# Head selectors and router logits with their weights in halves of 64 tokens

### What does this kernel compute?

```
def _L0_attn_ref(x, Wq, Wk, Wv, Wa, ba, Wo, gamma, beta):
    ...
    k = heads(xn @ Wk)
    ...
    knorm = jnp.linalg.norm(k, axis=-1, keepdims=True)
    k = k / jnp.maximum(knorm, NORM_EPS)

    def step(S, inp):
        q_t, k_t, v_t, a_t = inp
        S = a_t[..., None] * S + k_t[..., None] * v_t[..., None, :]
        o_t = jnp.einsum('bhji,bhj->bhi', S, q_t)
        return (S, o_t)
    ...
def _L0_ffn_ref(hidden_states, gate_w, w_gate, w_up, w_down, sw_gate, sw_up, sw_down):
    ...
    logits = x.astype(jnp.float32) @ gate_w.astype(jnp.float32).T
    scores = jax.nn.softmax(logits, axis=-1)
    topk_w, topk_i = jax.lax.top_k(scores, K)
    ...
```

### What was edited?

Each product of a head selector and of the logits, 128 tokens as weights, becomes two products with 64 tokens as weights each. The outputs go to partitions 0 to 63 and 64 to 127 of the same bank, which are the two halves of the array's columns; CB is 64, P is 128.

```
                             for t in range(NT):
-                                last = nc.tensor.matmul(bank[:, t * E:(t + 1) * E], XT2[:, t * P:(t + 1) * P], GW[:, :], start=True, stop=True)
+                                for b in range(0, P, CB):
+                                    last = nc.tensor.matmul(bank[b:b + CB, t * E:(t + 1) * E], XT2[:, t * P + b:t * P + b + CB], GW[:, :], start=True, stop=True)
                         elif kind == "s":
                             pe.wait_ge(s.k_squared, g * NP_ + n + 1)
                             for t in range(NT):
-                                last = nc.tensor.matmul(bank[:, t * 2:t * 2 + 2], KSQ[:, n % 2, t * P:(t + 1) * P], SELH[:, :], start=True, stop=True)
+                                for b in range(0, P, CB):
+                                    last = nc.tensor.matmul(bank[b:b + CB, t * 2:t * 2 + 2], KSQ[:, n % 2, t * P + b:t * P + b + CB], SELH[:, :], start=True, stop=True)
```

### What does the profiler show before the change?

How to read it: one execution, slowest core, us unless ns; L and a number is a source line. 1 busy time by engine, 2 the same in 40 slices (tenths; PEclk the granted TensorE clock), 3 DMA queues, 4 the chain that set the end, 5 groups by cost and what they waited for, 6 DMA issues and landing times. The chain is left out here.

```text
span 1301.1 us, 48914 instructions
## 1 busy us (share of the span) xinstructions
PE 1262.8 (97%) x20656; PEld 1029.0 (79%) x20656; DVE 994.7 (76%) x2139; ACT 830.2 (64%) x1533; POOL 875.6 (67%) x948
## 2 busy tenths in 40 slices
PE   6899999999999999999999979999999999999998
PEld 4788888888888888888888867777777777777776
DVE  4888788888888988888888767687666666666665
ACT  4566657667767666765766745666666666666664
POOL 5476577568558557756856875677777776777775
PEclk8999999999999999999999979999999999999999
DMA  8000000000000000000000000000000000000000
GB/s 234 30 4 4 3 4 4 3 4 3 4 4 3 4 4 4 4 3 4 4 4 3 4 3 1 1 9 9 9 13 13 9 9 9 9 9 9 9 9 17
DMA packets 18121, 15.78 MB, mean 12 GB/s; under 512 B 2816, under 2 KB 15472, under 8 KB 17904
## 3 DMA queue, kind: packets, MB, share of 16 engines
q1 hardware_dynamic: 17904, 12.65, 3.4%
HBM read 8.45 MB, written 4.19 MB: 10 GB/s over the span
## 5 line engine op out<-in xcount | busy, mean ns | idle before, releaser
L1439 POOL TENSOR_TENSOR HGL<-HG,HGH 128x512 fp32r<-128x512 f32 x222 | 287.9, 1300 | 146.3 <-ACT HGH L1372 144.7
L1040 DVE TENSOR_TENSOR Z<-Z,TT 128x512 f32<-128x512 f32 x384 | 269.7, 744 | 33.5 <-PE L L758 23.6
L1476 DVE TENSOR_TENSOR TU<-SG,U 128x512 f32<-128x512 f32 x176 | 120.1, 683 | 126.4 <-ACT SG L1416 63.5
L1416 ACT ACTIVATE SG<-G 128x512 f32<-128x512 f32 x224 | 133.3, 595 | 110.0 <-PE G L329 109.8
L1372 ACT ACTIVATE HGH<-HG 128x512 fp32r<-128x512 f32 x224 | 140.6, 627 | 37.4 <-DVE HG L1480 33.9
L1480 DVE TENSOR_TENSOR HG<-TU,C 128x512 f32<-128x512 f32 x176 | 120.9, 687 | 6.1
L755 PEld LDWEIGHTS L<-Z 64*64 64x64 f32 x6144 | 100.9, 135 | 24.2 <-DVE Z L1040 18.6
L965 POOL TENSOR_TENSOR Z<-Z,AL 128x512 f32<-128x512 f32 x64 | 90.2, 1419 | 43.3 <-ACT Z L849 24.4
L839 ACT ACTIVATE Z<-PJ 128x512 f32<-128x512 f32 x64 | 38.4, 601 | 126.8 <-PE PJ L329 126.8
L755 PE MATMUL L<-Z 64*64 64x32 f32 x6144 | 111.8, 221 | 3.6 <-DVE Z L1040 3.3
L1065 DVE COPY_PREDICATED AC<-MASK,L 128x512 f32<-128x512 uint32 x128 | 110.0, 859 | 0.0
(11 more groups left out here) (204 smaller groups left out, 3193.0 us busy)
## 6 DMA issues: line engine op xcount, KB each, us to landing
out<-X SPq DMA_DIRECT2D x15, 256.0 KB, 2.3
GUR<-in_L_ffn_w_gate SPq DMA_DIRECT2D x1, 704.0 KB, 16.6
GUR<-in_L_ffn_w_up SPq DMA_DIRECT2D x1, 704.0 KB, 6.8
WD<-in_L_ffn_w_down SPq DMA_DIRECT2D x1, 704.0 KB, 4.9
X<-in_L_attn_x SPq DMA_DIRECT2D x2, 256.0 KB, 3.3
Z<-in_L_attn_Wk SPq DMA_DIRECT2D x1, 256.0 KB, 3.0
Z<-in_L_attn_Wa SPq DMA_DIRECT2D x1, 256.0 KB, 3.8
Z<-in_L_attn_Wq SPq DMA_DIRECT2D x1, 256.0 KB, 4.0
```

The lines of the kernel that those rows point to most:

```text
L1040: nc.vector.tensor_tensor(z, z, run, ALU.mult).then_inc(s.up, 1)
L1416: nc.scalar.activation(SG[0:rows, n % 2, :], G[n % 2][0:rows, :], ACT.Silu).then_inc(s.silu_done, 1)
L1439: nc.gpsimd.tensor_tensor(HGL[0:rows, n % RING, :], HG[0:rows, n % RING, :], HGH[0:rows, n % RING, :].bitcast(F32), ALU.subtract).then_inc ...
L1476: nc.vector.tensor_tensor(TU[:, n % 2, :], SG[:, n % 2, :], U[n % 2][:, :], ALU.mult).then_inc(s.tu_done, 1)
```

### How long did it take before?

| | before |
|---|---|
| time, median of three | 1302.58 us |
| the profiled execution: its own time / its span | 1302.86 us / 1301.1 us |
| TensorE matmuls (PE): busy, recorded | 1262.8 us (97%), 20,656 |
| TensorE weight loads (PEld): busy | 1029.0 us (79%) |
| VectorE (DVE) busy | 994.7 us (76%) |
| ScalarE (ACT) busy | 830.2 us (64%) |
| GpSimd (POOL) busy | 875.6 us (67%) |
| head selectors, L714: first and last start, recorded | 19.8 and 734.7 us, x512 |

### What was predicted before the run?

TensorE, never visibly idle, and VectorE, nearly as full, were taken to pace the attention stage in turns. 79 x 0.32 = 25 us, times 0.55, gives 14 us; 1302.6 - 14 = 1288.6, predicted 1288.5 us, range 1274 to 1301 us.

### Did it help?

The kernel needs nearly the same time, 0.28% less.

| | before | after |
|---|---|---|
| time, median of 22 runs each | 1303.22 us | 1299.62 us |
| ratio | | 0.9972, 95% interval 0.9964 to 0.9981 |
| the profiled execution: its own time / its span | 1302.86 / 1301.1 us | 1305.49 / 1303.7 us |
| PE busy, 100 to 700 us | 597.2 us | 587.6 us |
| period of a group of 512 tokens, groups 2 to 14 | 46.69 us | 46.59 us |

The kernel became faster by 0.28%, 3.6 us. The forecast was a gain of 14 us, and 1299.62 us lies inside its range of 1274 to 1301 us; the size was four times too large. The profiled execution after is the slowest of its 22: its mean granted clock was 0.986, and the six runs with a mean of 0.995 or more took 1297.2 to 1297.5 us.

The account below looks back on a forecast made before the run.

Parts of the forecast that it names:

- The price of an item: Head selectors and logits in the attention stage: an item goes from 0.85 to 0.53 us, 0.32 us less, 25 us over 79.
- The feared case: Loads into the two halves do not overlap: an item takes 1.7 us, kernel 1336 us; slower by over 0.2%: 0.06.
- Items without gain at level 2: VectorE runs without a gap at level 3, so a shorter head selector at level 2 only lets TensorE wait.
- The failed step: Attention stage: a bit over half of the items, two or three in five, lie on the path: 25 x 0.55 = 14 us.

### Why was the prediction right in direction and four times too large?

The kernel became faster by 3.6 us (ratio 0.9972, 0.9964 to 0.9981) where 14 us were forecast. The main cause of so small a gain: TensorE, though 97% busy, was not what most of the shortened items ended on. In each group of 512 tokens five items were shortened. Three of them lie beside ScalarE's emptying of a PSUM bank, and what the other two save is in large part taken back one step later: at level 3 of the first half by a chain on GpSimd and ScalarE, at level 5 of the second half by ScalarE and VectorE. With three quarters of the work of all these items left out, twice what the halves save, the kernel still took 1297.4 us, 0.48% less than before.

**The price of an item: right.** It said that an item of 0.85 us would become one of 0.53 us, since products with 64 tokens as weights on alternating halves took 33 ns each elsewhere in the trace. It became 0.56 to 0.57 us. The Trainium skill's page "TensorEngine Tiling (Array Packing)", section "Key Properties", says that different tiles of the array load weights and multiply in parallel; the trace agrees. The feared case, in which halves do not overlap and the kernel takes 1336 us, did not come.

**The term that was left out.** Behind a projection, which uses the whole array, the item of halves starts 0.32 us after the last product's start, where an item of whole tiles started after 0.23 us. So 0.09 us of about 0.32 go in three items of a group: the one at level 3 of the first half, where it counts (0.24 us saved instead of 0.32), and the two at level 2, which bring nothing anyway. The fourth item behind a projection, at level 5 of the second half, had waited for its bank before the change as well. That section also says that a change of tiling mode drains the engine, and the trace agrees, with these 0.09 us.

**Items without gain at level 2: right place, wrong engine.** It said that at level 2 of both halves VectorE's updates would swallow the saving. The steps there, from a level's first product to that of the next level, did stay at 3.61 us. But what ends them is the bank: the items lie between the projections of k and q, or k and a, into the same PSUM bank, and ScalarE takes 0.60 us to empty it of k. Before, the item of 0.85 us ended just as that copy did, at 404.24 us against 404.19; after, the weight load of q waits 0.21 us for it. With k's copy cut to half its columns on top of the change (0.38 us) the median steps fell to 3.43 and 3.42 us, with VectorE's work as before. With three of an item's four products left out they stayed at 3.61 us. The same page, section "PSUM Bottleneck", says that tiling speeds up TensorE but not the evacuation of PSUM, so that after a fourfold speedup the copy may limit; the trace shows the copy as the limit already at the smaller speedup here, with the 0.21 us.

**The failed step: a bit over half of the items count.** It took the waits of VectorE for TensorE behind level 3 (0.46 us) and behind level 5 of the second half (1.26 us) as proof that time saved just ahead of them is kept. Time is saved there: level 3 took 2.57 us instead of 2.81, level 4 of the second half 2.59 instead of 2.92. But the next steps grew, from 3.24 to 3.51 us and from 3.35 to 3.50 us. The forecast followed an item to the next wait only, and not to the one after.

At level 3, TensorE's transposes of the normed tokens wait for ScalarE, which waits for GpSimd. That wait went from 0.4 to 2.2 us between 100 and 700 us. It occurs in every second group, where the step behind level 3 went from 3.30 to 3.88 us in six of seven groups. The other groups kept what they saved at level 3; they ran in 46.23 us instead of 46.60. The loss of 0.58 us is more than the 0.2 us saved just before. The excess goes with a small GpSimd instruction ahead of the transposes: it took 0.20 us when it began just before VectorE's update of the keys and queries, and 0.51 to 0.57 us with the change, when it began after that update. In the six kernels with the whole power on GpSimd it began before the update and took 0.20 us in 12 such groups, and began after it and took 0.48 to 0.73 us in the other 30. No run moved this instruction alone, so its share is read from the timing.

In the second half of a group the items at levels 4 and 5 together saved 0.33 us in 7 of 13 groups, which is what one of them saves: the second started 0.3 us later behind its projection (0.72 and 0.54 us instead of 0.38 and 0.24), since ScalarE had not yet emptied its bank of q. In four groups the projection between the two items also waited for VectorE to read the first item's result, and the step of level 5 grew by 0.14 to 0.15 us. In one group it grew by 0.36 us, and in one by 1.06 us, where TensorE paused 0.84 us and the trace names no cause; this last group alone is 0.08 of the mean growth of 0.15 us.

**What the runs show of it.** With GpSimd's power of the key norms cut to a quarter of its columns from the second group on in both kernels, the kernel without the change took 1303.1 us and that with it 1296.7 us: on that base the change is worth 6.4 us instead of 3.6, and the step behind level 3 stayed at 3.28 us. The ratios to the kernel before, 0.9953 (0.9935 to 0.9971) and 0.9972 (0.9964 to 0.9981), have intervals that overlap, so the steps in the traces are the firmer sign that GpSimd's chain takes back part of the gain: 0.25 us a group against 0.10, some 2 us in all, where the medians say 2.8. The rest of the shortfall lies, as far as the traces tell, in the 0.09 us and at level 5 of the second half, where no run took away the wait for ScalarE's copies of q or for VectorE's read.

**Parts do not add.** The halves for the two items that seemed free, alone, gave a ratio of 1.0009 (0.9997 to 1.0020), and for the three others, alone, 0.9998 (0.9980 to 1.0016); together 0.9972. In the traces the two items alone do gain in the second half of a group: levels 4 to 6 took 8.99 us together, against 9.15 before and 9.05 with the whole change. They lose it in the first half, where levels 2 to 4 took 9.90 us against 9.69 both before and with the whole change: the transposes' wait is there, while levels 2 and 3 are 0.10 and 0.08 us longer than with the whole change. Why that is so stays open, and so does why the medians gain more than the traces: the profiled executions show 0.10 us a group for the change, 1.5 us in 15 groups, and the medians show 3.6 us.

### What carries over to other kernels?

An engine at 97% is not the limit at each place: before a saving is counted, look up which wait its neighbours would fall into, two steps on and not one, and whether the shortened item only fills the time in which another engine empties a double buffer. Where the next work is into the bank that was left two items ago, the shortest useful length of the item between is the evacuation (here 0.60 us of copy plus the way to it), and anything below that bought nothing here. Leaving most of the item out, in one run, gives an idea of what shortening it can bring before the change is built; it is no strict ceiling, since the parts do not add and a wait can grow by more than was saved.

### What did the runs show of the hardware?

- Four products of 128 by 128 float32 weights with two moving columns took 0.85 to 0.88 us; as eight products of 128 by 64 weights on alternating halves of the array they took 0.56 to 0.57 us.
- The first weight load after a change from whole-array products to halves came 0.32 us behind the last product's start (403.55 to 403.87 us), with its own product. With whole tiles the load came at the last product's start (403.16 us) and the next product 0.23 us behind it.
- GpSimd's power on 128 by 16 float32 took 2.93 us and on 128 by 4 it took 1.04 us, so that 12 columns cost 1.9 us.
- A GpSimd instruction on 128 by 4 float32 (NBA) took 0.20 us where it began just before VectorE's update of 128 by 512 float32, and 0.48 to 0.73 us where it began while that update ran.
